# One attention and feed-forward layer on eight cores: ScalarE takes x(0)'s high part ahead of the second q weights', w_v is loaded behind w_ffn, and the unread products around x(0)'s transposes are 19 and 4

## The chip, the cores and the metric

The kernel runs on the 8 cores of one Trainium2 chip, each core with four of the 32 sequences and its own copy of the weights; no core waits for another. The metric is the device time in microseconds (us) of the slowest core. The engines are TensorE (PE, with its weight loads PEld), VectorE (DVE), ScalarE (ACT), GpSimd (POOL) and SyncE (SP), whose queue (SPq) issues every transfer.

## What is computed

The reference, cut to what matters. x is 32 x 512 x 256 in float32; there are 16 q heads and 4 k and v heads of 64.

```python
h = layernorm(x)
q, k, v = h @ wq.T, h @ wk.T, h @ wv.T
q, k = rmsnorm(q, q_norm_w), rmsnorm(k, k_norm_w)
scores = q @ k.T / 8, masked to the 128 newest keys of each query
x = x + (softmax(scores) @ v) @ wo.T
h = layernorm(x)
gate = softmax(h @ gate_w.T)                         # 8 experts
t = einsum("nh,erh->ner", h, lora_U)                 # rank 16
x = x + h @ weight.T + einsum("ne,eor,ner->no", gate, lora_V, t) / 16
```

## The kernel before

A core works on 16 tiles of 128 rows. Each large product is written in float32r as three: high part by high part, low part of the row operand by high, high by low part of the weights (`three`, lines 868 to 870). So every weight is split once: it is loaded into `w_plain`, ScalarE copies its high part (`high_weights`, line 385), and VectorE subtracts that from the plain weight to get the low part (`low_weights`, line 567). The weights come in seven pieces: 0 and 1 are the two halves of the first eight heads' q weights, 2 is k and v, 3 the other eight heads' q weights ("the second q weights"), 4 w_ffn (with gate and lora_U), 5 w_o, 6 w_v (lora_V). x goes the same way: VectorE takes its statistics and centres it (lines 587 to 601), TensorE transposes it against the identity (line 874), ScalarE copies the high part (`high_x`, line 394), VectorE the low part (`low_x`, line 613).

The work is a software pipeline written out by hand. Each engine has a function `step(T)`, and in it a fixed list of calls for different tiles: in step T, x(T) is transposed and its first q projection made, tile T - 1 gets its k, v and second q projections, tile T - 2 its scores, tile T - 3 its probabilities, and so on to the store. An engine takes its list strictly in order and waits at each entry on semaphores, so the place of a call in the list decides what stands behind it. The lists also hold the preparation of the weights, as calls under `if T == 0`, `if T == 1` and `if T == 2`: these set the order of the start. The transfers are issued in order by SyncE's `step`.

What the start looks like, on each engine: SyncE issues the weights and x (lines 246 and 238). ScalarE copies high parts as transfers land, then tile 0's q, its squares (line 431) and so on; `w_o`'s high part stands in step 1, ahead of tile 0's transposed q (line 448), and `w_ffn`'s in step 1 behind tile 0's k (line 423). VectorE makes the low parts, and sums tile 0's squares (`sum_q`, line 645) behind the low part of the k and v weights. GpSimd raises the sums to the power -0.5 (`q_power`, line 303, on eight columns), scales q (line 310) and the probabilities (line 334). TensorE begins with `keep_busy` (line 1038): products of the identity with itself into a bank that nothing reads, 14 before x(0)'s transposes and 9 behind them; each stands in the trace as two records. The transposed probabilities and tails later lie in the same memory as `w_plain`, so their first writers wait for the low parts of the weights (`weights_split`).

Of the kernel before, what the change touches and what calls it, by code (L numbers as in the profile page):

```python
# [83 lines left out]
def layer(nc, x, w_qkv, w_o, w_ffn, w_v, norm_w, out):  # L84
    ctx = ExitStack()
    with ctx:
# [145 lines left out]
        @block.sync  # L232
        def _(sp):

            def load_x(T):
                if live(T):
                    wait(sp, s_x1, done(T - WIDE))
                    sp.dma_start(xs[:, T % WIDE], x[T * P:(T + 1) * P, :]).then_inc(s_x[T % WIDE], 16)

            def store(T):  # L240
                if live(T):
                    sp.wait_ge(s_ob, done(T))
                    sp.dma_start(out[T * P:(T + 1) * P, :], ob_of(T)).then_inc(s_st[T % 2], 16)

            def load_weight(n):
                sp.dma_start(plain(n), WEIGHTS[n][0].rearrange("(c p) n -> p c n", p=P)).then_inc(s_w[n], 16)

            def load_norm_weights():
                sp.dma_start(nw[:], norm_w).then_inc(s_nwl, 16)

            def skew_values(T):
                if live(T):
                    sp.wait_ge(s_v, done(T))
                    if T == 0:
                        sp.wait_ge(s_zero, 2)
                    if live(T - 3):
                        sp.wait_ge(s_y, done(T - 3))
                    for m in range(CHUNKS):
                        own = QUARTER * (2 * m + 1)
                        sp.dma_start(v_skew[P - own:P, T % DEEP, m], v_own[0:own, T % DEEP]).then_inc(s_vs[T % DEEP], 16)  # L260
                        if slot(T) < TPS - 1:
                            sp.dma_start(v_skew[0:P - own, (T + 1) % DEEP, m], v_own[own:P, T % DEEP]).then_inc(s_vs[(T + 1) % DEEP], 16)

            def step(T):
                store(T - 12)
                skew_values(T - 7)
                if T == 0:
                    load_weight(6)
                    load_weight(1)
                    load_weight(0)  # L270
                    load_norm_weights()
                if T == 1:
                    load_weight(3)
                    load_weight(2)
                if T == 2:
                    load_weight(4)
                    load_weight(5)
                load_x(T)

            for T in range(0, TILES + 12):  # L280
                step(T)

            for n in range(2):
                sp.wait_ge(s_st[n], 16 * (TILES // 2))
# [93 lines left out]
        def _(act):  # L378

            def high_weights(n):  # L380
                if n == W_FFN:
                    act.wait_ge(s_wc, 1)
                else:
                    act.wait_ge(s_w[n], 16)
                nc.scalar.activation(WEIGHTS[n][1], plain(n), ACT.Copy, scale=1.0 / RANK if n == W_V else 1.0).then_inc(s_wh[n], 1)
# [123 lines left out]
            def step(T):  # L509
                copy_q(T - 1, 1)  # L510
                exps(T - 2, 1)
                exps(T - 2, 2)
                gate_exp(T - 6)
                square_k(T - 1)
                store_probs(T - 3, 3)
                if T == 0:
                    high_weights(1)
                    high_weights(0)
                    high_weights(6)
                    high_weights(3)  # L520
                high_x(T)
                store_probs(T - 3, 0)
                store_probs(T - 3, 2)
                store_v(T - 1)
                if T == 1:
                    high_weights(5)
                store_qT(T - 1, 0)
                high_tg(T - 6)
                high_h(T - 5)
                exps(T - 2, 3)  # L530
                if T == 0:
                    high_weights(2)
                copy_q(T, 0)
                square_q(T, 0)
                exps(T - 2, 0)
                high_y(T - 3, 0)
                high_y(T - 3, 1)
                store_kT(T - 1)
                if T == 1:
                    high_weights(4)  # L540
                square_q(T, 1)
                store_qT(T - 1, 1)
                store_probs(T - 2, 1)
# [19 lines left out]
        def _(dve):  # L563
# [208 lines left out]
            def step(T):  # L772
                if T == 2:
                    centre_ffn_weights()
                norm_k(T - 2)
                low_h(T - 6)
                if T == 1:
                    low_weights(3)
                if T == 3:
                    low_weights(4)  # L780
                x_var_eps(T - 1)
                add_x(T - 5)
                if T == 0:
                    set_masks()
                    low_weights(1)
                    norm_weights_product()
                    low_weights(0)
                x_statistics(T)
                add_x1(T - 7)
                inverse(T - 3, 3)  # L790
                if T == 1:
                    low_weights(2)
                if T == 2:
                    low_o_weights(1)
                sum_q(T - 1, 0)
                h_statistics(T - 5)
                inverse(T - 3, 0)
                x_mean_and_var(T)
                centre_x(T)
                low_y(T - 4, 0)  # L800
                low_y(T - 4, 1)
                mask_and_max(T - 2, 1)
                mask_and_max(T - 2, 2)
                mask_and_max(T - 2, 3)
                mask_and_max(T - 2, 0)
                gate_max(T - 6)
                gate_max_normed(T - 6)
                h_mean_and_var(T - 5)
                inverse(T - 2, 1)
                sum_q(T - 1, 1)  # L810
                inverse(T - 2, 2)
                gate_inverse(T - 6)
                if T == 1:
                    low_lora_weights()
                sum_k(T - 1)
                low_x(T)
                gate_t(T - 6)
                store_tails(T - 3)
                low_tg(T - 6)
                h_var_eps(T - 5)  # L820
                if T == 2:
                    low_o_weights(0)
                eps_squares(T)

            def last_tiles():
# [39 lines left out]
        def _(pe):  # L865
# [168 lines left out]
            def keep_busy(n, bank=B_Q[0]):  # L1034


                for _ in range(n):
                    nc.tensor.matmul(ps[:, bank, 0:P], ident[:], ident[:], start=True, stop=True)
# [27 lines left out]
                add_lora(c)  # L1066

            pe.wait_ge(s_const, CONSTANTS)
            keep_busy(14)

            def step(T):
                if live(T - 1):
# [63 lines left out]
                if live(T - 6):  # L1136
                    add_lora(T - 6)
                if T == 0:
                    keep_busy(9)
                if live(T):  # L1140
                    freed(pe, (s_ps[2], T - 3), (s_mm[0], T - 2), (s_qT[1], T - 2), (s_qsq[0], T - 1))
                    project_q(T, 0)
# [46 lines left out]
```

## Time and profile before

| what | before |
|---|---|
| median of 3 timed runs | 306.16 us (305.93 to 307.28) |
| profiled execution, its own time | 307.35 us |
| its span, slowest core (core 2) | 305.6 us |
| spans of the eight cores | 302.8 to 305.6 us |
| TensorE busy, core 2 | 293.9 us (96%) |
| ScalarE, GpSimd, VectorE busy | 243.2, 211.1, 203.8 us |
| chain that ended last, TensorE's share | 83% |

How to read it: the time is the span of the slowest core and what lies outside it; a span runs from the first to the last instruction of a core. Engines are busy in parallel, and a busy TensorE is not TensorE at its peak. Times in a timeline are us from the core's own start. A row of the timeline gives start, duration, engine, line, operation, what is written from what, the shape, the count, and in brackets how long the engine was idle before it and what ended that. A q behind an engine's name is its queue. The granted clock of TensorE is a share of 2.4 GHz; it has two levels, 1.0 and 0.5.

### The profile page before, as it was taken

The numbers are of one execution on the slowest core, as the hardware profiler recorded it, in microseconds if no ns is written. First come the engines' busy times: TensorE is split into PE (matmuls) and PEld (weight loads), VectorE is DVE, ScalarE is ACT, GpSimd is POOL, SyncE is SP. The second block draws the span as 40 slices with busy tenths as digits, with TensorE's granted clock in tenths as the row PEclk, the third lists the DMA queues.
The fourth block names the chain that finished last, engine by engine and source line by source line (L and its number), as shares of the span: only waits on it lengthen the run. The fifth ranks groups of instructions, "written<-read, shape, count | busy, mean of one in ns | idle before, by whom it ended". The sixth has DMA issues, their size and how long they took to land.

```text
span 305.6 us, 9177 instructions; the slowest of 8 cores (302.8 to 305.6 us)
## 1 busy us (share of the span) xinstructions
PE 293.9 (96%) x2906; PEld 259.6 (85%) x2906; DVE 203.8 (67%) x979; ACT 243.2 (80%) x840; POOL 211.1 (69%) x254
## 2 busy tenths in 40 slices
PE   6798999999999999999999999999999999999995
PEld 6666778988898988989898988989898898989984
DVE  5687767577665868577567757667566847666555
ACT  3389999888988788788888878788878878879522
POOL 5077999876968676776867676796867687663400
PEclk9799999999999999999999999999999999999999
DMA  6940100010101020110102022010101001010001
GB/s 147 295 127 20 34 3 1 25 32 0 36 4 54 0 66 9 39 32 4 53 2 71 1 61 63 2 38 3 52 3 53 2 25 31 2 38 19 0 19 53
DMA packets 11567, 11.61 MB, mean 38 GB/s; under 512 B 1664, under 2 KB 10752, under 8 KB 11520
## 3 DMA queue, kind: packets, MB, share of 16 engines
q1 hardware_dynamic: 11520, 11.03, 12.5%
q8 instruction: 24, 0.39, 0.5%
q14 instruction: 23, 0.19, 0.2%
HBM read 5.25 MB, written 2.10 MB: 24 GB/s over the span
## 4 chain that ended last, share of the span: by engine, by line
PE 83%; POOL 5%; issue 5%; DMA 2%; DVE 2%; ACT 1%; SPq 1%; POOLq 0%; ACTq 0%; DVEq 0%
PE ps L868 14%; PE ps L870 13%; PE ps L869 13%; PE ps L913 11%; PE ps L946 9%; PE ps L922 9%; PE ps L874 8%; PE ps L954 3%; DMA w_plain<-w_qkv 2%; PE ps L931 2%; POOL q_r L303 2%; POOL soft L334 1%; POOL q_raw L310 1%; PE ps L970 1%; DVE soft L662 1%
## 5 line engine op out<-in xcount | busy, mean ns | idle before, releaser
L456 ACT ACTIVATE soft<-soft,neg_max 128x160 f32<-128x160 f32 (+4 forms) x256 | 102.0, 409 | 9.6 <-DVE neg_max L662 9.6
L334 POOL TENSOR_TENSOR soft<-soft,rden 128x512 f32<-128x512 f32 x64 | 66.7, 1043 | 34.1 <-DVE rden L669 34.1
L662 DVE CUSTOM_DVE_ANT_0 soft<-ps,mask_band 128x160 f32<-128x160 f32 (+4 forms) x256 | 58.6, 299 | 18.9 <-PE ps L913 18.9
L303 POOL TENSOR_TENSOR q_r<-q_ms,minus_half 128x8 f32<-128x8 f32 x32 | 52.9, 1652 | 6.9 <-DVE q_ms L645 6.9
L456 ACT ACTIVATION_READ_ACCUMULATOR soft<-soft,neg_max 128x1 f32 x256 | 50.5, 197 | 0.0
L467 ACT ACTIVATE w_plain<-ps 128x512 f32<-128x512 f32 x64 | 37.7, 598 | 11.3 <-PE ps L922 11.3
L868 PE MATMUL ps<-wqkv_h,xT_h 128*128 128x512 f32 x96 | 40.8, 424 | 1.0 <-DVE xT_l L613 1.0
L922 PE MATMUL ps<-ident,soft 128*128 128x128 f32 x256 | 38.5, 273 | 0.7 <-POOL soft L334 0.7
L868 PE MATMUL ps<-wo_h,yT_h 128*128 128x256 f32 x128 | 38.7, 303 | 0.1
L913 PE MATMUL ps<-kT,qT 64*128 64x160 f32 (+4 forms) x512 | 38.0, 297 | 0.8 <-ACT kT L423 0.6
L870 PE MATMUL ps<-wqkv_l,xT_h 128*128 128x512 f32 x96 | 38.0, 396 | 0.0
L869 PE MATMUL ps<-wqkv_h,xT_l 128*128 128x512 f32 x96 | 37.9, 395 | 0.0
L913 PEld LDWEIGHTS ps<-kT,qT 64*128 64x128 f32 x512 | 34.3, 187 | 3.8 <-issue 3.0
L870 PE MATMUL ps<-wo_l,yT_h 128*128 128x256 f32 x128 | 36.1, 282 | 0.0
L869 PE MATMUL ps<-wo_h,yT_l 128*128 128x256 f32 x128 | 36.0, 281 | 0.0
L645 DVE TENSOR_REDUCE q_ms<-squares 128x8 f32<-128x520 f32 x32 | 21.8, 680 | 20.3 <-ACT squares L431 20.2
L310 POOL TENSOR_TENSOR q_raw<-q_raw,q_r 128x512 f32<-128x512 f32 x32 | 33.6, 1049 | 1.4
L327 POOL TENSOR_TENSOR w_plain<-soft,rden 128x128 f32<-128x128 f32 x64 | 25.0, 401 | 10.6 <-DVE rden L669 10.5
L922 PEld LDWEIGHTS ps<-ident,soft 128*128 128x128 f32 x256 | 29.9, 140 | 2.5 <-issue 1.6
L439 ACT ACTIVATE q_raw<-ps 128x512 f32<-128x512 f32 x32 | 19.5, 608 | 13.7 <-PE ps L870 13.7
L946 PEld LDWEIGHTS ps<-w_plain,v_skew 128*64 128x64 f32 x480 | 25.9, 137 | 5.1 <-issue 4.8
L946 PE MATMUL ps<-w_plain,v_skew 128*64 128x128 f32 x480 | 29.5, 276 | 0.1
(107 smaller groups left out, 656.5 us busy)
## 6 DMA issues: line engine op xcount, KB each, us to landing
v_skew<-v_own SPq DMA_DIRECT2D x28, 96.0 KB, 2.1
xs<-x SPq DMA_DIRECT2D x16, 128.0 KB, 3.4
out<-ob SPq DMA_DIRECT2D x16, 128.0 KB, 1.9
w_plain<-w_qkv SPq DMA_DIRECT2D x2, 512.0 KB, 7.6
w_plain<-w_o SPq DMA_DIRECT2D x1, 1024.0 KB, 13.1
v_skew<-v_own SPq DMA_DIRECT2D x28, 32.0 KB, 1.9
w_plain<-w_qkv SPq DMA_DIRECT2D x2, 256.0 KB, 4.6
w_plain<-w_ffn SPq DMA_DIRECT2D x1, 392.0 KB, 9.0
```

Of the source, the lines that this page charges most:

```text
L303: pool.tensor_tensor(q_r[:, T % DEEP, c], q_ms[:, T % DEEP, c], minus_half[:, 0:8], ALU.pow).then_inc(s_qr[n], 1)
L310: pool.tensor_tensor(q, q, q_r[:, T % DEEP, 8 * n:8 * n + 8].unsqueeze(2).to_broadcast([P, 8, HD]), ALU.mult).then_inc(s_qn[n], 1)
L334: pool.tensor_tensor(chunk, chunk, rden[:, T % DEEP, g].unsqueeze(3).to_broadcast([P, 2, 2, P]), ALU.mult).then_inc(s_pn[g], 1)
L456: last = nc.scalar.activation(probs, probs, ACT.Exp, bias=neg_max[:, T % DEEP, g, half, i:i + 1], scale=-1.0, accum_out=den[:, T % DEEP, g ...
L467: nc.scalar.activation(pT[:, T % 2, g].rearrange("p i e q -> p (i e q)"), ps[:, B_PT[g]], ACT.Copy).then_inc(s_ps[g], 1)
L662: last = nc.vector.tensor_tensor_reduce(soft_of(T, g, half)[:, SPAN * i + begin:SPAN * (i + 1)], ps[:, B_S[g][half], 2 * P * i + begin:2 * ...
L868: nc.tensor.matmul(out, stat_h, mov_h, start=first, stop=False, skip_group_check=onto_ended)
L869: nc.tensor.matmul(out, stat_l, mov_h, start=False, stop=False, skip_group_check=onto_ended)
L870: return nc.tensor.matmul(out, stat_h, mov_l, start=False, stop=last, skip_group_check=onto_ended)
L913: last = nc.tensor.matmul(ps[:, B_S[g][half], 2 * P * i + begin:2 * P * i + SPAN], qT[rows, T % 2, p, n], kT[rows, p, keys + begin:keys + ...
L922: last = nc.tensor.transpose(ps[:, B_PT[g], at:at + P], soft_of(T, g, half)[:, QUARTER + P * i:QUARTER + P * (i + 1)], ident[:])
L946: last = nc.tensor.matmul(ps[HD * half:HD * half + HD, B_Y + n, P * p:P * p + P], v_skew[:, T % DEEP, m, cols], pT[:, T % 2, CHUNKS * p + ...
```

## The change

It moves three things in the lists of the start and changes two counts; nothing is computed otherwise. SyncE issues w_v (128 KB) between w_ffn and w_o, no longer first. ScalarE's list has x(0)'s high part ahead of the second q weights', and w_v's high part behind w_ffn's, no longer ahead of the second q weights'. VectorE's list has w_v's low part at the end of step 2, no longer in step 1. TensorE makes 19 unread products before x(0)'s transposes and 4 behind them. VectorE's functions stand one line further down in the changed file.

```diff
--- before.py
+++ after.py
@@ -265,7 +265,6 @@
                 store(T - 12)
                 skew_values(T - 7)
                 if T == 0:
-                    load_weight(6)
                     load_weight(1)
                     load_weight(0)
                     load_norm_weights()
@@ -274,6 +273,7 @@
                     load_weight(2)
                 if T == 2:
                     load_weight(4)
+                    load_weight(6)
                     load_weight(5)
                 load_x(T)
 
@@ -516,9 +516,9 @@
                 if T == 0:
                     high_weights(1)
                     high_weights(0)
-                    high_weights(6)
+                high_x(T)
+                if T == 0:
                     high_weights(3)
-                high_x(T)
                 store_probs(T - 3, 0)
                 store_probs(T - 3, 2)
                 store_v(T - 1)
@@ -538,6 +538,7 @@
                 store_kT(T - 1)
                 if T == 1:
                     high_weights(4)
+                    high_weights(6)
                 square_q(T, 1)
                 store_qT(T - 1, 1)
                 store_probs(T - 2, 1)
@@ -810,8 +811,6 @@
                 sum_q(T - 1, 1)
                 inverse(T - 2, 2)
                 gate_inverse(T - 6)
-                if T == 1:
-                    low_lora_weights()
                 sum_k(T - 1)
                 low_x(T)
                 gate_t(T - 6)
@@ -820,6 +819,7 @@
                 h_var_eps(T - 5)
                 if T == 2:
                     low_o_weights(0)
+                    low_lora_weights()
                 eps_squares(T)
 
             def last_tiles():
@@ -1066,7 +1066,7 @@
                 add_lora(c)
 
             pe.wait_ge(s_const, CONSTANTS)
-            keep_busy(14)
+            keep_busy(19)
 
             def step(T):
                 if live(T - 1):
@@ -1136,7 +1136,7 @@
                 if live(T - 6):
                     add_lora(T - 6)
                 if T == 0:
-                    keep_busy(9)
+                    keep_busy(4)
                 if live(T):
                     freed(pe, (s_ps[2], T - 3), (s_mm[0], T - 2), (s_qT[1], T - 2), (s_qsq[0], T - 1))
                     project_q(T, 0)
```

TensorE, from its start to the first projection of tile 0 (line 1038 are the unread products, line 874 the transposes of x(0)):

```order
-L1038 MATMUL ps<-ident 128x128 x14
-L874 MATMUL ps<-ident,xc 128x128 x2
-L1038 MATMUL ps<-ident 128x128 x9
+L1038 MATMUL ps<-ident 128x128 x19
+L874 MATMUL ps<-ident,xc 128x128 x2
+L1038 MATMUL ps<-ident 128x128 x4
 L868 MATMUL ps<-wqkv_h,xT_h 128x512
 L869 MATMUL ps<-wqkv_h,xT_l 128x512
```

Five of the 23 unread products have moved ahead of the transposes.

ScalarE before, its first rows and a place in step 1 (`wqkv_h` 128x512 are pieces 1 and 0, 128x2x512 the second q weights and then k and v; `xT_h` is x(0)'s high part, `q_raw` tile 0's q; below, `kT` of tile 0, w_ffn, and the squares and transposed q of the step):

```order
L385 ACTIVATE wqkv_h<-w_plain 128x512 x2
L385 ACTIVATE wv_h<-w_plain 128x256
L385 ACTIVATE wqkv_h<-w_plain 128x2x512
L394 ACTIVATE xT_h<-ps 128x256
L385 ACTIVATE wqkv_h<-w_plain 128x2x512
L439 ACTIVATE q_raw<-ps 128x2x4x64
...
L423 ACTIVATE kT<-ps,qk_w 128x2x128
L385 ACTIVATE wffn_h<-w_plain 128x784
L431 ACTIVATE squares<-ps 128x2x4x64
L448 ACTIVATE qT<-ps 128x4x4x32
```

And with the change:

```order
L385 ACTIVATE wqkv_h<-w_plain 128x512 x2
L394 ACTIVATE xT_h<-ps 128x256
L385 ACTIVATE wqkv_h<-w_plain 128x2x512 x2
L439 ACTIVATE q_raw<-ps 128x2x4x64
...
L423 ACTIVATE kT<-ps,qk_w 128x2x128
L385 ACTIVATE wffn_h<-w_plain 128x784
L385 ACTIVATE wv_h<-w_plain 128x256
L431 ACTIVATE squares<-ps 128x2x4x64
L448 ACTIVATE qT<-ps 128x4x4x32
```

x(0)'s high part now stands right behind the first q weights, and w_v's between w_ffn's and tile 1's second squares.

VectorE before, in step 1 and at the end of step 2 (`wv_l` is w_v's low part, `k_ms` the sum of k's squares, `xT_l` x's low part, `k_n` the scaled k, `wffn_l` the low part of w_ffn):

```order
L645 TENSOR_REDUCE q_ms<-squares 128x8
L582 SCALAR_TENSOR_TENSOR wv_l<-w_plain,wv_h 128x256
L630 TENSOR_REDUCE k_ms<-squares 128x4
L613 TENSOR_TENSOR xT_l<-ps,xT_h 128x256
...
L630 TENSOR_REDUCE k_ms<-squares 128x4
L613 TENSOR_TENSOR xT_l<-ps,xT_h 128x256
L578 TENSOR_TENSOR wo_l<-w_plain,wo_h 128x1024
L623 TENSOR_SCALAR squares<-x_mv 128x20
L638 TENSOR_TENSOR k_n<-ps,k_r 128x256
L567 TENSOR_TENSOR wffn_l<-w_plain,wffn_h 128x784
```

And with the change:

```order
L646 TENSOR_REDUCE q_ms<-squares 128x8
L631 TENSOR_REDUCE k_ms<-squares 128x4
L614 TENSOR_TENSOR xT_l<-ps,xT_h 128x256
...
L631 TENSOR_REDUCE k_ms<-squares 128x4
L614 TENSOR_TENSOR xT_l<-ps,xT_h 128x256
L579 TENSOR_TENSOR wo_l<-w_plain,wo_h 128x1024
L583 SCALAR_TENSOR_TENSOR wv_l<-w_plain,wv_h 128x256
L624 TENSOR_SCALAR squares<-x_mv 128x20
L639 TENSOR_TENSOR k_n<-ps,k_r 128x256
L568 TENSOR_TENSOR wffn_l<-w_plain,wffn_h 128x784
```

w_v's low part has left step 1, and stands behind the second half of w_o's low part, ahead of tile 1's scaled k and w_ffn's low part. GpSimd's list is the same in both.

## Rows read from the trace of the kernel before

**Rows 1.** The cores: span and mean granted TensorE clock, profiled execution.

```profile
core 1: 304.3 us, clock 1.000
core 2: 305.6 us, clock 0.994
core 3: 302.8 us, clock 0.999
...
core 6: 305.3 us, clock 0.993
```

**Rows 2.** Timeline, TensorE, core 2: start, us, engine, line, operation, count, idle before.

```profile
2.50 5.16 PE L1038 MATMUL ps<-ident 128*128 128x128 f32 x28 [2.50 <-POOL bar_earlier L352]
9.80 0.69 PE L874 MATMUL ps<-ident,xc 128*128 128x128 f32 x2 [2.14 <-DVE xc L601]
10.28 3.51 PE L1038 MATMUL ps<-ident 128*128 128x128 f32 x18
13.55 0.48 PE L868 MATMUL ps<-wqkv_h,xT_h 128*128 128x512 f32 x1
```

**Rows 3.** Timeline of TensorE, core 3, the same four.

```profile
2.49 6.29 PE L1038 MATMUL ps<-ident 128*128 128x128 f32 x28 [2.49 <-POOL bar_earlier L352]
8.62 0.42 PE L874 MATMUL ps<-ident,xc 128*128 128x128 f32 x2
8.87 2.17 PE L1038 MATMUL ps<-ident 128*128 128x128 f32 x18
10.80 0.48 PE L868 MATMUL ps<-wqkv_h,xT_h 128*128 128x512 f32 x1
```

**Rows 4.** Timeline of VectorE, core 2.

```profile
8.71 0.43 DVE L587 BATCH_NORM_STATS2 x_stats<-xs 128x6 f32<-128x256 f32 x1 [0.43 <-DMA xs<-x]
...
11.65 0.42 DVE L613 TENSOR_TENSOR xT_l<-ps,xT_h 128x256 fp32r<-128x256 f32 x1 [1.90 <-ACT xT_h L394]
...
13.60 1.21 DVE L567 TENSOR_TENSOR wqkv_l<-w_plain,wqkv_h 128x1024 fp32r<-128x1024 f32 x1
16.36 0.69 DVE L645 TENSOR_REDUCE q_ms<-squares 128x8 f32<-128x520 f32 x1 [1.55 <-ACT squares L431]
...
18.05 0.41 DVE L582 SCALAR_TENSOR_TENSOR wv_l<-w_plain,wv_h 128x256 fp32r<-128x256 f32 x1
```

**Rows 5.** Timeline of ScalarE, core 2.

```profile
10.29 1.06 ACT L385 ACTIVATE wqkv_h<-w_plain 128x1024 fp32r<-128x1024 f32 x1 [2.43 <-DMA w_plain<-w_qkv]
11.25 0.37 ACT L394 ACTIVATE xT_h<-ps 128x256 fp32r<-128x256 f32 x1
...
18.94 1.92 ACT L385 ACTIVATE wo_h<-w_plain 128x2048 fp32r<-128x2048 f32 x1
```

**Rows 6.** Timeline of SyncE's queue, core 2.

```profile
0.74 0.38 SPq L246 DMA_DIRECT2D w_plain<-w_v  x1
...
5.41 0.97 SPq L246 DMA_DIRECT2D w_plain<-w_o  x1
```

**Rows 7.** DMA issues, core 2: KB each, us to landing.

```profile
w_plain<-w_o SPq DMA_DIRECT2D x1, 1024.0 KB, 13.1
```

**Rows 8.** Timeline of ScalarE, cores 1 and 6, where w_o's high part starts.

```profile
18.43 1.92 ACT L385 ACTIVATE wo_h<-w_plain 128x2048 fp32r<-128x2048 f32 x1 [1.08 <-DMA w_plain<-w_o]
...
18.36 1.92 ACT L385 ACTIVATE wo_h<-w_plain 128x2048 fp32r<-128x2048 f32 x1 [1.58 <-DMA w_plain<-w_o]
```

**Rows 9.** Windows, core 6: stretch, PE, PEld, DVE, ACT, POOL, PEclk, DMA, GB/s.

```profile
25.00:26.00 1.00, 1.00 (x13) 1.00 (x10) 0.73 (x9) 1.00 (x7) 0.86 (x1) 0.50 0.08 25
```

**Rows 10.** Timeline of ScalarE, core 2, tile 0's first exponential.

```profile
26.13 0.38 ACT L456 ACTIVATE soft<-soft,neg_max 128x96 f32<-128x96 f32 x1 [0.40 <-DVE neg_max L662]
```

**Rows 11.** Timelines of VectorE and GpSimd, core 2.

```profile
29.98 1.22 DVE L578 TENSOR_TENSOR wo_l<-w_plain,wo_h 128x1024 fp32r<-128x1024 f32 x1
...
30.78 1.90 POOL L303 TENSOR_TENSOR q_r<-q_ms,minus_half 128x8 f32<-128x8 f32 x1
```

**Rows 12.** Instructions of line 303, core 2: ns min/median/max, first and last start.

```profile
L303 POOL TENSOR_TENSOR q_r<-q_ms,minus_half x32: 1635/1639/1902, 17.1 to 263.2; 128x8 f32<-128x8 f32 x32
```

## Prediction

> **What bounds the kernel now.** The time is that of the slowest core, so I read the cores first. Core 3 ends at 302.8, cores 2 and 6 at 305.6 and 305.3 [rows 1], though all eight do the same work. TensorE's timeline shows where core 2 loses it. Its 14 unread products (28 records) end at 2.50 + 5.16 = 7.66, then it stands for 2.14 until x(0) is centred, and the two transposes and the nine unread products behind them take 0.69 and 3.51 [rows 2]. On core 3, which had no gap there, the same work takes 0.42 and 2.17 [rows 3]: a record there costs 2.17 / 18 = 0.12. The first projection starts at 13.55 and at 10.80, and what follows keeps step: 305.6 - 13.55 = 292.05 and 302.8 - 10.80 = 292.0. So a microsecond in the first 14 is a microsecond at the end, until another gate takes over.
>
> Next I read the two engines that feed the projection, on core 2. VectorE has x(0) at 8.71, takes its low part only at 11.65 after a wait of 1.90 for ScalarE, ends the low part of the kv weights at 13.60 + 1.21 = 14.81, and sums tile 0's first q squares at 16.36 [rows 4]. ScalarE waits 2.43 for the second q weights' transfer and takes x(0)'s high part behind them, at 11.25 [rows 5], though the transposes ended at 9.80 + 0.69 = 10.49. That costs nothing yet: x(0)'s low part is ready at 12.07, and TensorE is in its unread products until 13.55.
>
> The second gate is w_o. SyncE issues it at 5.41 [rows 6], it lands 13.1 later [rows 7], so at 18.5, and ScalarE, which takes everything in its written order, turns to its high part at 18.94: 0.4 to spare. Cores 1 and 6 have none: they wait 1.08 and 1.58 for w_o and start it at 18.43 and 18.36 [rows 8]. From there core 1 needs 304.3 - 18.43 = 285.9 and core 6 305.3 - 18.36 = 286.9. The 1.0 between them goes with core 6's granted clock, which stands at 0.50 (1.2 GHz) in the stretch at 25 [rows 9].
>
> The profiled execution took 307.35 for a span of 305.6, so 1.75 lies outside. The median of the timed runs, 306.16, less 1.75 is 304.4: what a core needs that waits for w_o at full clock.
>
> **The change part by part.**
>
> *w_v leaves the front of SyncE's queue.* Its slot there is 0.38 long [rows 6], and everything up to w_ffn is issued, and so lands, about 0.4 earlier: x(0) at 8.3 instead of 8.71. w_v is now issued right ahead of w_o. w_o therefore keeps both its slot and the bytes ahead of it: I take its landing as unchanged. If the engines that carry it fall out of step otherwise, 0.4 either way is the bound (the slot).
>
> *19 and 4 unread products.* 23 in all, as before, so TensorE's work is the same; five of them now stand ahead of the transposes. On core 2 ten more records end at 7.66 + 10 x 0.12 = 8.9; x(0) comes 0.4 earlier, so its transposes start at 9.80 - 0.4 = 9.4. The gap shrinks from 2.14 to 0.5, and I expect the clock to stay up. On core 3 the records end at 8.78 + 1.2 = 10.0, where the transposes had begun at 8.62: there the change costs over a microsecond at this place.
>
> *x(0)'s high part ahead of the second q weights'.* Core 2: transposes 9.4 to 9.8 (core 3's 0.42), high part to 10.2 (0.37), low part to 10.65 (0.42); the four unread products are over by then (8 x 0.12 = 1.0 after 9.8, so 10.8 at the latest). The first projection starts at about 10.7, not 13.55. But the second q weights' high part now waits for the transposes: 10.2 to 11.25 (1.06), their low part to 12.5 (1.21), and behind x(1)'s statistics (0.43) the kv weights' low part to 14.1 (1.21). The sum of squares, which queues behind it on VectorE, starts at 14.1 instead of 16.36: 2.2 earlier, not 2.8. Core 3 by the same steps: transposes done 10.4, low part of x(0) 11.2, weights 11.85 and 13.05, kv 14.7. Its sum stood 2.8 behind the projection (16.36 - 13.55), at 13.6; it loses 1.1 and would end at 303.9. Without any other gate core 2 would end at 305.6 - 2.2 = 303.4.
>
> *w_o then decides.* On core 2 ScalarE would reach w_o at 18.94 - 2.2 = 16.7, and waits there 1.8 for 18.5. Behind it on ScalarE stand tile 0's q copy, tile 1's squares and k's copy, all of which TensorE's scores need. With core 1's 285.9 core 2 ends at 18.5 + 285.9 = 304.4. Cores 1 and 6 start w_o where they do now; without a clock drop core 6 too would be at 304.3.
>
> *w_v's high part moves to behind w_ffn's.* What it frees at the front was idle time. At its new place it costs as much as another 256 columns, 0.37 [rows 5]. Tile 0's first exponential had 0.40 of idle time ahead of it [rows 10], which hides it on core 2, and squares and q copy of tile 1, which it delays, have 0.40 less to spare. Bounds: 0, and 0.37 on a core whose ScalarE is already late from w_o. I take 0, since core 2's row is that of the slowest core.
>
> *w_v's low part moves from tile 1's step to the end of tile 2's.* At the old place 0.41 of VectorE [rows 4] go; the sum of k's squares behind it waits for ScalarE anyway. At the new place it stands between w_o's second low part (29.98 to 31.2) and k's scaling, the centred w_ffn's low part and a run of statistics. Beside it GpSimd runs a power on eight columns that took 1.90 [rows 11] where the median of 32 is 1.64 [rows 12]: this one, alone of those shown, was held 0.26, and it began while w_o's low part ran. So the new product costs between 0, if the power gets through as soon as w_o's part is over or GpSimd has slack there, and 0.41, if the power is held to the end of this one too and nothing behind it has slack. I take 0, as the power is already waiting when the new product begins, and keep 0.41 for the range and as a rival. The Trainium skill, "SBUF — State Buffer", section "SBUF: two separate sides", says that GpSimd and a VectorE operation with two SBUF inputs share a port pair that one of them holds for its whole instruction; the 0.26 agrees with it, and if the pair went to VectorE twice running the sum would be 306.6.
>
> *The sum*, against the profiled execution: slowest span 304.4 + 1.75 = 306.15, so 306.2; that is 1.2 under the profiled 307.35, but level with the median 306.16, whose slowest core already ended by w_o.
>
> **The rivals.**
>
> *w_o lands early (faster).* If no core's w_o is late in the timed executions, the start decides: slowest 303.9 (core 3's sum) + 1.75 = 305.7, 0.5 under the median. For: core 3 shows no loss to w_o, with the same 292.0 from its projection as core 2. Against: w_o's bytes and slot stay, and the median equals a w_o-bound core. If moreover the first products go on every core as on core 2 (28 records in 5.16, not 6.29), core 3's place gains 1.1 and the slowest would be at 302.8 + 1.75 = 304.6 or less.
>
> *The clock falls behind the wait for w_o (slower).* The earlier TensorE gets through its first projections, the longer it stands for w_o: 0.4 to spare become 1.8 of waiting on core 2, and cores 1 and 6 wait longer too. Where the clock then falls as on core 6, the core needs 286.9: 18.5 + 286.9 + 1.75 = 307.2. It decides if one late core of eight is hit. With w_v's high part unhidden, 0.37, and its low part holding GpSimd, 0.41, it is 307.9. For: core 6 was hit at a wait of 1.58. Against: core 1, at 1.08, was not, and the median runs show none.
>
> *w_v's low part holds the power (slower by little).* 306.15 + 0.41 = 306.6 on every core. For: the row at 1.90. Against: a power waits once, and the operation behind w_o's low part there today lets it through.
>
> *The gap stays.* If ten more records don't keep core 2's clock up, it ends as before w_o's gate allows, near 305.6 or 307.3 in time; this is counted with the rival before.
>
> **How the numbers follow.** 0.5% of 306.16 is 1.5, about what a measurement of this kernel tells from no change: under 304.6 is faster, over 307.7 slower. The forecast, w_o-bound at full clock, 305.9 to 306.4: 0.36; the same with the power held, 306.5 to 306.8: 0.13. w_o early, 305.0 to 305.8: 0.18, and with early clocks under 304.6: 0.05. Clock falls, 307.0 to 307.9: 0.28, of which 0.08 end over 307.7. So faster 0.05, slower 0.08, the rest 0.87 no change. The range leaves out the early clocks, the top of the last case and the low end of the second: 305.1 to 307.6.
>
> **What would show it.** Right: no idle gap over 1 ahead of x(0)'s transposes on any core, and their clock at full; first projections at 10 to 11.3; the low parts of the second q and kv weights some 1.2 apart right behind x(0)'s; ScalarE waiting 1 to 2 for w_o on the late cores, w_o still landing at 16 to 18.5; slowest core's span less its w_o start at 285.9 (286.9 with a clock of 0.50). The power beside w_v's low part still at 1.90: port free; at 2.3: held. Wrong: w_o landing before 16.5 everywhere, a slowest core that has no wait for w_o, or a span under 303.

## The result, and the profile after

The changed kernel is slower: median 308.64 us (306.96 to 309.03, 18 runs) against 307.19 (305.93 to 308.17, 18 runs) for the kernel before beside it, ratio 1.0051, 95% interval [1.0036, 1.0066]. The forecast was 306.2, no change, and the time lies outside the range of 305.1 to 307.6. The profiled execution took 308.67 for a span of 306.9, so 1.77 lies outside. Some executions of several kernels ran some per cent longer, with cores of one die or both at a much lower clock (the kernel before up to 345.97), and the medians, ratios and counts of cores below are taken without them.

The cores of the changed kernel (span, mean granted TensorE clock) answer to [rows 1]:

```profile
core 2: 302.1 us, clock 1.000
core 3: 305.9 us, clock 0.989
...
core 5: 304.0 us, clock 1.000
core 6: 306.9 us, clock 0.989
```

Two cores have a lowered clock and are 1.9 and more behind every other one. Core 2, the slowest before, is now the fastest. Before, its clock had fallen at the start, behind the gap of 2.14: it stood at 0.50 from 9.8 to 13. Its start now went as planned; these rows of TensorE's timeline answer to [rows 2] (the last is the first projection):

```profile
2.49 6.15 PE L1038 MATMUL ps<-ident 128*128 128x128 f32 x38 [2.49 <-POOL bar_earlier L352]
8.48 0.40 PE L874 MATMUL ps<-ident,xc 128*128 128x128 f32 x2
8.72 1.06 PE L1038 MATMUL ps<-ident 128*128 128x128 f32 x8
9.81 0.50 PE L868 MATMUL ps<-wqkv_h,xT_h 128*128 128x512 f32 x1
```

The gap of 2.14 is gone and the projection starts at 9.81, not 13.55. The late cores are others. ScalarE's timeline, first cores 3 and 5 where w_o's high part starts, then core 6 up to tile 1's transposed q; the first three answer to [rows 8]:

```profile
17.57 1.92 ACT L385 ACTIVATE wo_h<-w_plain 128x2048 fp32r<-128x2048 f32 x1 [1.38 <-DMA w_plain<-w_o]
...
18.11 1.92 ACT L385 ACTIVATE wo_h<-w_plain 128x2048 fp32r<-128x2048 f32 x1 [1.19 <-DMA w_plain<-w_o]
...
18.56 1.92 ACT L385 ACTIVATE wo_h<-w_plain 128x2048 fp32r<-128x2048 f32 x1 [2.02 <-DMA w_plain<-w_o]
...
22.17 0.88 ACT L385 ACTIVATE wffn_h<-w_plain 128x784 fp32r<-128x784 f32 x1
22.91 0.43 ACT L385 ACTIVATE wv_h<-w_plain 128x256 fp32r<-128x256 f32 x1
23.22 0.62 ACT L431 ACTIVATE squares<-ps 128x512 f32<-128x512 f32 x1
23.70 0.62 ACT L448 ACTIVATE qT<-ps 128x512 f32<-128x512 f32 x1
```

From w_o's start core 5 needs 304.0 - 18.11 = 285.9, as core 1 did before. Core 6 needs 306.9 - 18.56 = 288.3 and core 3 305.9 - 17.57 = 288.3. The 2.4 between them is the clock. TensorE's timeline, core 6 and then core 5, from the transposes of tile 0's second q half (line 874) through its scores (line 913) to the next projection:

```profile
21.99 0.66 PE L874 MATMUL ps<-ident,q_raw 128*128 128x128 f32 x4 [1.09 <-ACT squares L431]
22.58 0.71 PE L913 MATMUL ps<-kT,qT 64*128 64x96 f32 x8
24.46 2.83 PE L913 MATMUL ps<-kT,qT 64*128 64x32 f32 x24 [1.17 <-ACT qT L448]
27.22 0.79 PE L868 MATMUL ps<-wqkv_h,xT_h 128*128 128x512 f32 x1
...
22.33 0.63 PE L874 MATMUL ps<-ident,q_raw 128*128 128x128 f32 x4 [1.04 <-POOL q_raw L310]
22.89 0.71 PE L913 MATMUL ps<-kT,qT 64*128 64x96 f32 x8
24.02 1.55 PE L913 MATMUL ps<-kT,qT 64*128 64x32 f32 x24 [0.42 <-ACT qT L448]
25.51 0.50 PE L868 MATMUL ps<-wqkv_h,xT_h 128*128 128x512 f32 x1
```

TensorE waits twice here, the second time for the transposed q, which on ScalarE stands behind w_o's, w_ffn's and w_v's high parts. On core 5 the first wait ends late, with GpSimd's scaled q, and 0.42 is left of the second; on core 6 it ends with ScalarE's squares, and the second is 1.17. The same 24 score products then take 2.83 instead of 1.55. The windows of that stretch, cores 6 and 5 (columns as in [rows 9]):

```profile
24.50:31.30 6.80, 6.80 (x36) 5.72 (x36) 3.43 (x29) 4.21 (x20) 2.25 (x3) 0.50 0.00 1
...
24.50:31.30 6.80, 5.74 (x43) 4.46 (x42) 6.31 (x38) 6.75 (x31) 4.95 (x5) 1.00 0.12 36
```

Core 6 runs all 6.8 at 0.50 (1.2 GHz), core 5 at 1.00. At half speed 6.80 does what 3.40 do at full; core 5 got 5.74 done. 5.74 - 3.40 = 2.34, the 2.4 of above. In the kernel before, core 6 had 0.50 only from 24.6 to 28.0, behind a second wait of 0.87:

```profile
23.96 2.27 PE L913 MATMUL ps<-kT,qT 64*128 64x32 f32 x24 [0.87 <-ACT qT L448]
```

Each run lists its cores' mean clocks. I call a core lowered at 0.995 or less. In the changed kernel that is 44 of 144 cores (18 runs), and in every run the slowest core is one of them. Of the 44, 25 have a mean of 0.991 or less, as cores 3 and 6 have with their 6.8 at half clock, and 19 have 0.993 or 0.994, as core 6 had before with 3.4. In the runs of the kernel before beside the experiments it is 30 of 680, and 26 of these are of the second kind; a fall at the start, as on core 2, is counted there too. So the change made falls both more frequent and longer.

The fall also splits the times of the kernel before. Of those 85 runs, the 59 without a lowered core took 305.69 to 306.65, the 26 with one 307.12 to 308.75. Of its 18 runs beside the changed kernel, 10 lie over 307.1.

### The profile page after: what moved, and what is told of

It reads as the page before. It is cut to its first block, busy times and chain, and to the rows that moved or that the text cites. A ratio compares the mean times of both kernels' runs of the same rounds, so it can differ in the third digit from the quotient of the medians.

```text
span 306.9 us, 9177 instructions; the slowest of 8 cores (302.1 to 306.9 us)
## 1 busy us (share of the span) xinstructions
PE 296.8 (97%) x2906; PEld 261.1 (85%) x2906; DVE 204.4 (67%) x979; ACT 243.2 (79%) x840; POOL 211.7 (69%) x254
## 4 chain that ended last, share of the span: by engine, by line
PE 83%; DMA 4%; POOL 4%; issue 4%; ACT 2%; SPq 2%; DVE 1%; POOLq 0%; ACTq 0%; DVEq 0%
PE ps L868 14%; PE ps L870 13%; PE ps L869 13%; PE ps L913 11%; PE ps L946 9%; PE ps L922 9%; PE ps L874 8%; DMA w_plain<-w_o 4%; PE ps L954 3%; PE ps L931 2%; POOL soft L334 1%; SPq L246 1%; POOL q_r L303 1%; PE ps L970 1%; POOL q_raw L310 0%
## 5 line engine op out<-in xcount | busy, mean ns | idle before, releaser
L868 PE MATMUL ps<-wqkv_h,xT_h 128*128 128x512 f32 x96 | 41.5, 432 | 0.4 <-DVE wqkv_l L568 0.2
L913 PE MATMUL ps<-kT,qT 64*128 64x160 f32 (+4 forms) x512 | 39.4, 304 | 1.8 <-ACT qT L448 1.2
L913 PEld LDWEIGHTS ps<-kT,qT 64*128 64x128 f32 x512 | 35.6, 193 | 4.9 <-issue 4.1
L688 DVE COPY w_plain<-ps 128x512 f32<-128x512 f32 x16 | 11.1, 692 | 26.0 <-PE ps L931 26.0
## 6 DMA issues: line engine op xcount, KB each, us to landing
w_plain<-w_o SPq DMA_DIRECT2D x1, 1024.0 KB, 12.2
```

The lines of the kernel that those rows point to most:

```text
L868: nc.tensor.matmul(out, stat_h, mov_h, start=first, stop=False, skip_group_check=onto_ended)
L913: last = nc.tensor.matmul(ps[:, B_S[g][half], 2 * P * i + begin:2 * P * i + SPAN], qT[rows, T % 2, p, n], kT[rows, p, keys + begin:keys + ...
```

## The experiments

Each ratio is against the kernel before on the same chip, and none of these kernels leaves anything out of the computation. The kernel before stood at 306.24 beside e1, e2, e3 and e5 (6 lowered cores of 240), at 306.40 beside e4, e9, e10 and e11, on another chip (15 of 248), and at 306.43 beside e13 to e16, on a third (9 of 192). As times fall into two groups, a median can jump from one to the other; the ratio isn't the quotient of the medians.

| kernel | w_v issued | w_v's high part | lowered cores | median us | ratio, 95% interval |
|---|---|---|---|---|---|
| changed | ahead of w_o | behind w_ffn's | 44 of 144 | 308.64 | 1.0051 [1.0036, 1.0066] |
| e2, start alone | first | early | 3 of 88 | 306.04 | 0.9996 [0.9975, 1.0017] |
| e1, w_v alone | ahead of w_o | behind w_ffn's | 16 of 72 | 308.06 | 1.0054 [1.0036, 1.0072] |
| e9 | first | behind w_ffn's | 13 of 88 | 307.58 | 1.0013 [0.9988, 1.0039] |
| e5 | ahead of w_o | ahead of w_o's | 17 of 96 | 307.74 | 1.0033 [1.0008, 1.0058] |
| e4 | behind w_o | behind w_ffn's | 21 of 96 | 308.10 | 1.0032 [1.0007, 1.0058] |
| e11 | behind w_o | step 2 | 14 of 96 | 306.71 | 1.0008 [0.9982, 1.0034] |
| e10, made twice | ahead of w_o | behind w_ffn's | 30 of 56 | 309.03 | 1.0067 [1.0045, 1.0089] |
| e3, filled | ahead of w_o | behind w_ffn's | 2 of 96 | 306.79 | 1.0022 [1.0007, 1.0036] |
| e13, x(3) held | ahead of w_o | behind w_ffn's | 3 of 96 | 305.22 | 0.9966 [0.9948, 0.9985] |
| e14, e2 held | first | early | 0 of 72 | 305.47 | 0.9963 [0.9948, 0.9978] |
| e15, before held | first | early | 3 of 80 | 306.14 | 0.9993 [0.9976, 1.0011] |
| e16, w_v held too | behind w_o's landing | step 2 | 0 of 48 | 305.19 | 0.9951 [0.9932, 0.9969] |

**The two halves of the change, e1 and e2.** e1 has only w_v's three moves:

```diff
                 if T == 0:
-                    load_weight(6)
                     load_weight(1)
...
                     load_weight(4)
+                    load_weight(6)
...
                     high_weights(0)
-                    high_weights(6)
...
                     high_weights(4)
+                    high_weights(6)
...
-                if T == 1:
-                    low_lora_weights()
...
                     low_o_weights(0)
+                    low_lora_weights()
```

> The kernel before with w_v's three moves alone (load behind w_ffn, high part behind w_ffn's, low part at the end of step 2); x(0)'s high part stays behind the second q weights', unread products stay 14 and 9. Theory (the longer wait for w_o lets TensorE's clock halve on more cores, and that comes from the earlier start): the first projection stays near 13 on a core with a gap, the waits for w_o stay at 0 to 1.6, one core of eight or none has a lowered clock, 306.5 to 307.5 against 307.2 before. Rival (w_v's 0.43 on ScalarE behind w_ffn's, where tile 1's transposed q is late, is what starves TensorE): clock halved for 6.8 on the cores that wait over 1 for w_o, 308.0 to 308.7.

e2 has only the rest of the diff (x(0)'s high part, 19 and 4):

> The kernel before with the two changes at the start alone (x(0)'s high part ahead of the second q weights', unread products 19 and 4); w_v stays first in the queue, its high part ahead of the second q weights', its low part in step 1. Theory (the earlier start lengthens the wait for w_o): ScalarE waits 0.5 to 1.6 for w_o as in the changed kernel less up to 0.8 (w_v's high part and slot at the start), cores that wait over 1 halve their clock, 307.5 to 308.5. Rival (w_v's high part in the late stretch starves TensorE): no more halved clocks than before, w_o at full clock decides, 305.9 to 306.8.

The theory fell here, and the rival's times came: the start by itself costs nothing (0.9996, 3 lowered cores of 88), and w_v's moves by themselves cost what the whole change does (1.0054). The rival of e1 went too far in one thing: of the three cores that wait over 1 for w_o in its profiled execution, only the one that waits 1.94 fell. On cores without the gap at the start, e2 moves the first projection little (10.0 to 11.5; before 10.8 to 12.0 but for core 2), so their waits for w_o stay at 1.01 or less.

**Is it the clock? e3.**

```diff
+                if T == 2:
+                    keep_busy(4, 3)
...
                     transpose_q(T - 2, 1)
...
                     scores(T - 2, 1)
+                if T == 2:
+                    keep_busy(4, 3)
```

> The changed kernel with four unread products more ahead of the transposes of tile 0's second q half in step 2 and four behind its scores, into a bank that nothing reads then; they stand where TensorE waits 1.09 and 1.17 on core 6. Theory (2.4 us of the slowest core are lost to halved clocks that begin in these waits): granted clock at 1.0 from 22 to 31 on all or nearly all cores, slowest span 304.3 to 305.3, time 306.0 to 307.0. Rival (the time is lost in the wait for w_o itself, whatever the clock): 308.6 or, with up to 1 us of added products on the path, 309.6.

The time came as the theory had it (306.79); the slowest span, 305.7, is over its 305.3. Core 5 of e3 waited longer for w_o than any core above, 2.27. Its timelines (ScalarE, then TensorE) and its window:

```profile
18.72 1.92 ACT L385 ACTIVATE wo_h<-w_plain 128x2048 fp32r<-128x2048 f32 x1 [2.27 <-DMA w_plain<-w_o]
...
20.66 1.05 PE L1038 MATMUL ps<-ident 128*128 128x128 f32 x8
22.15 0.66 PE L874 MATMUL ps<-ident,q_raw 128*128 128x128 f32 x4 [0.44 <-ACT squares L431]
22.74 0.72 PE L913 MATMUL ps<-kT,qT 64*128 64x96 f32 x8
23.39 1.16 PE L1038 MATMUL ps<-ident 128*128 128x128 f32 x8
24.63 1.55 PE L913 MATMUL ps<-kT,qT 64*128 64x32 f32 x24
```

```profile
22.00:29.00 7.00, 6.20 (x56) 5.13 (x56) 5.41 (x41) 6.90 (x27) 4.31 (x5) 1.00 0.01 1
```

The clock stayed at 1.00, the 24 products took 1.55, and core 5 ended at 304.5, 285.8 behind w_o's start. So the wait for w_o is paid once, as predicted; what the change costs beyond it is the clock. The filling isn't free: the four cores that don't wait for w_o need 293.5 to 295.0 from their first projection, against 292.3 on those of the changed kernel. That fits e3's staying over the kernel before.

**Which of w_v's moves? e9, e5, e4, e11, e10.** e9 issues w_v first again and leaves its high part late:

```diff
+    load_weight(6)
     load_weight(1)
...
     load_weight(4)
-    load_weight(6)
     load_weight(5)
```

> The changed kernel with w_v issued first in the queue again, its high part still behind w_ffn's and its low part at the end of step 2. Theory (slot and high part add up): x(0) and the projections 0.4 later than in the changed kernel, waits for w_o 0.4 shorter, TensorE's late gaps 0.3 longer than with the start's change alone; lowered clocks between the two, 5 to 15 of 88, 306.3 to 307.8. Rival (w_v's slot ahead of w_o is all, for instance because its bytes delay w_o): 306.1 as with the start's change alone. Other rival (the high part is all): 308.0 to 308.7.

TensorE's timeline from the same transposes, core 4 of e2 and then cores 4 and 6 of e9 (an edit shifts the line numbers behind it, here by one):

```profile
22.01 0.63 PE L875 MATMUL ps<-ident,q_raw 128*128 128x128 f32 x4 [0.89 <-POOL q_raw L310]
22.56 2.40 PE L914 MATMUL ps<-kT,qT 64*128 64x96 f32 x32
```

```profile
22.67 0.63 PE L874 MATMUL ps<-ident,q_raw 128*128 128x128 f32 x4 [1.16 <-POOL q_raw L310]
23.23 0.72 PE L913 MATMUL ps<-kT,qT 64*128 64x96 f32 x8
24.36 1.55 PE L913 MATMUL ps<-kT,qT 64*128 64x32 f32 x24 [0.41 <-ACT qT L448]
...
21.95 0.66 PE L874 MATMUL ps<-ident,q_raw 128*128 128x128 f32 x4 [0.46 <-ACT squares L431]
22.54 0.72 PE L913 MATMUL ps<-kT,qT 64*128 64x96 f32 x8
24.42 2.82 PE L913 MATMUL ps<-kT,qT 64*128 64x32 f32 x24 [1.17 <-ACT qT L448]
```

Without w_v's high part ahead of it, the transposed q comes in time: the 32 score products run through. With it, TensorE stands a second time even where the first wait ended with GpSimd, 0.41. Where the first ended with ScalarE, the second is 1.17, and the clock halves. Both the count (13 of 88) and the time are as the theory had them.

e5 keeps the queue of the change and takes w_v's high part while ScalarE waits for w_o:

```diff
+    high_weights(6)
     high_weights(5)
...
     high_weights(4)
-    high_weights(6)
```

> The changed kernel with w_v's high part taken ahead of w_o's on ScalarE, in the time in which ScalarE waits for w_o, instead of behind w_ffn's. Theory (both the wait and the 0.43 behind it starve TensorE): w_o's high part starts as before on the late cores (w_v lands about 0.4 ahead of it), tile 1's transposed q comes 0.43 earlier, TensorE's gap ahead of its scores falls from 1.17 to about 0.75 on core 6, fewer cores with a halved clock, 306.5 to 307.6. Rival (only the wait for w_o counts): as many halved clocks as in the changed kernel, 308.4 to 308.7.

So the high part isn't all either: 17 of 96 cores are lowered without it, and the time is 0.1 over the theory's range. Issued later, w_v lets x(0) and the other weights land earlier while w_o lands no earlier (17.7 on average), and the wait for w_o grows, to 2.92 on core 2, which was halved.

e4 swaps the two transfers:

```diff
-    load_weight(6)
     load_weight(5)
+    load_weight(6)
```

> The changed kernel with w_o issued ahead of w_v, nothing else. Theory (what counts is how long TensorE stands between w_o's landing and its own arrival, and w_v's slot in the queue and its 0.43 on ScalarE each add to it): w_o lands about 0.3 to 0.4 earlier against the start of the projections, the waits for it fall to those of the kernel with the start's change alone (0 to 1.0), but w_v's high part is still in the late stretch; lowered clocks on 3 to 10 cores of 88, 306.0 to 307.0. Rival (w_v's high part behind w_ffn's is enough by itself): as many lowered clocks as in the changed kernel, over 20 of 88, 308.0 to 308.7.

The theory missed here, by its step on w_o: issue plus landing, averaged over the eight cores, is 17.5, in the changed kernel 17.1. Core 4 is the worst; its timelines of SyncE's queue and of ScalarE, and its row of the DMA issues (KB, us to landing):

```profile
4.57 1.23 SPq L246 DMA_DIRECT2D w_plain<-w_o  x1
...
19.00 1.92 ACT L385 ACTIVATE wo_h<-w_plain 128x2048 fp32r<-128x2048 f32 x1 [2.25 <-DMA w_plain<-w_o]
```

```profile
w_plain<-w_o SPq DMA_DIRECT2D x1, 1024.0 KB, 14.4
```

4.57 + 14.4 = 19.0, where ScalarE starts. The rival's time and nearly its count came (308.10; 21 of 96, where over 20 of 88 were asked), though not because the high part is enough by itself, as e5 and e9 show.

e11 is e4 with the high part out of that stretch as well:

```diff
     copy_q(T - 1, 1)
+    if T == 2:
+        high_weights(6)
     exps(T - 2, 1)
...
     high_weights(4)
-    high_weights(6)
```

> The changed kernel with w_o issued ahead of w_v and w_v's high part taken at the beginning of step 2, ahead of tile 0's exponentials, instead of behind w_ffn's. Theory (slot and high part both gone from the stretch before tile 0's second scores, and x(0) still 0.4 earlier): w_o lands about 0.4 earlier than before, lowered clocks on 0 to 4 of 88 cores, slowest span 303.6 to 304.2, time 305.4 to 306.0, under the kernel before by 0.1 to 0.3%. Rival (the first exponentials have no slack, so 0.4 of ScalarE shows): 306.2 to 306.6.

It misses theory and rival: 306.71 with 14 of 96 lowered, where 0 to 4 of 88 were expected. w_o came no earlier here either (mean 17.3). The second wait of its core 7, which waits 1.99 for w_o, is back at 0.87, and the clock stays up:

```profile
24.05 1.55 PE L914 MATMUL ps<-kT,qT 64*128 64x32 f32 x24 [0.87 <-ACT qT L448]
```

e10 doubles the late cost (the copy is read by nothing):

```diff
     nc.scalar.activation(WEIGHTS[n][1], plain(n), ACT.Copy, scale=1.0 / RANK if n == W_V else 1.0).then_inc(s_wh[n], 1)
+    if n == W_V:
+        nc.scalar.activation(spare[:], plain(n), ACT.Copy, scale=1.0 / RANK)
```

> The changed kernel with w_v's high part made a second time, into a buffer that nothing reads, right behind the first: ScalarE's cost in the late stretch is doubled, the queue and the start are those of the changed kernel. Theory (both add up to TensorE's wait): TensorE's gaps ahead of tile 0's second scores 0.3 longer on every late core, more cores with a halved clock than in the changed kernel (44 of 144), 308.6 to 309.2. Rival (w_v's work on ScalarE is hidden, only the wait for w_o counts): as many halved clocks as in the changed kernel, 308.3 to 308.7.

TensorE's second wait, core 5 of e10, is 1.48 where it was 1.17:

```profile
24.68 2.83 PE L916 MATMUL ps<-kT,qT 64*128 64x32 f32 x24 [1.48 <-ACT qT L451]
```

Lowered cores in order: neither move 3%, high part late 15%, slot late 18% (e5) and 15% (e11), both 22% (e1, e4) and 31% (changed), high part twice 54%. The two moves add up, as far as counts from different chips can be compared; the intervals of e9 and e11 take in no change, so the times by themselves don't show it.

The profiled executions show how. I take the kernel before, the changed one and all others but e3, and look at TensorE between 20 and 32, at its two waits around the transposes of tile 0's second q half, on 13 times 8 cores:

| first wait ended by | second wait, for the transposed q | cores | clock fell |
|---|---|---|---|
| GpSimd's scaled q | 0 to 0.72 | 88 | 0 |
| ScalarE's squares | 0.87 | 6 | 2 |
| ScalarE's squares | 1.17 to 1.18 | 6 | 6 |
| ScalarE's squares | 1.48 (e10) | 3 | 3 |
| ScalarE's squares, after 2.31 (e5) | none | 1 | 1 |

Where GpSimd ends the first wait, no clock fell, even behind a first wait of 1.17. Where ScalarE does, the core came late from w_o (it had waited 1.08 to 2.92), and each copy of w_v's high part lengthens its second wait by 0.3: from 0.87, where two of six fell, to 1.17 and more, where all nine did. The place in the queue decides how many cores are so late: 2 of 24 with w_v first, 14 of 48 with w_v behind w_ffn or w_o, none of 32 in e13 to e16 below. It is one execution per kernel.

**Taking the wait away, e13 to e16.** SyncE holds back what comes behind x(2). That is four transfers of 128 KB until w_o has landed, x(3) to x(6), and not the five that I expected: x(2) is still issued right behind w_o, and x(7) wasn't issued before w_o's landing anyway (19.12 against 18.5 on core 6 of the changed kernel):

```diff
+    if T == 3:
+        sp.wait_ge(s_w[W_O], 16)
     load_x(T)
```

> The changed kernel, where SyncE waits for w_o's landing before it issues x(3) and what follows (five transfers of 128 KB, today issued right behind w_o from 7.05 on and in flight beside it). Theory (the halved clocks come from the wait for w_o, and w_o shares the transfer engines with those 640 KB, worth up to 2.2 us at the 290 GB/s of that stretch): w_o lands at 15 to 16.5, ScalarE waits 0 to 0.4 for it, lowered clocks on 0 to 6 of 96 cores, slowest span 302.8 to 304.0 (projection at 9.8 to 11.1 and 292.3 behind it), time 304.5 to 305.8. Rival (transfers land in order, what is behind w_o costs it nothing): w_o lands at 17.2 as before, 308.6.

First core 6 of the changed kernel, then core 2 of e13, the slowest there: SyncE's queue (of e13 ScalarE too), and each time behind it the row of the DMA issues for w_o.

```profile
6.29 0.71 SPq L246 DMA_DIRECT2D w_plain<-w_o  x1
7.05 5.53 SPq L238 DMA_DIRECT2D xs<-x  x5
```

```profile
w_plain<-w_o SPq DMA_DIRECT2D x1, 1024.0 KB, 12.2
```

```profile
5.80 0.59 SPq L246 DMA_DIRECT2D w_plain<-w_o  x1
6.43 11.24 SPq L238 DMA_DIRECT2D xs<-x  x5
...
16.93 1.92 ACT L387 ACTIVATE wo_h<-w_plain 128x2048 fp32r<-128x2048 f32 x1
```

```profile
w_plain<-w_o SPq DMA_DIRECT2D x1, 1024.0 KB, 10.1
```

The second row of e13 takes together x(2), issued at 6.43, and the four that were held until 15.91. There w_o lands at 5.80 + 10.1 = 15.9, before ScalarE comes to it. Over the eight cores it lands at 16.37 on average instead of 17.13, 0.76 earlier and well under the 2.2 that I had put as the most. Five of eight cores don't wait for it, three wait 0.5 to 0.9, more than expected. The same changed kernel is now 0.34% faster than the one before. The other three:

> The kernel with the change's start alone (x(0)'s high part ahead, 19 and 4; w_v as in the kernel before), and x(3) and what follows held back until w_o has landed. Theory: no core waits for w_o, no lowered clocks, projection 0.4 later than in the changed kernel, slowest span 303.0 to 304.0, time 304.8 to 305.8. Rival (in order): 306.1 as without the hold.

> The kernel before, and x(3) and what follows held back until w_o has landed. Theory: w_o is no gate any more, and the start's own gap (2.14 on one core of eight) decides the slowest core: 303.2 to 305.6, time 305.0 to 307.0, so 0 to 0.4% under the kernel before and over the start's change with the same hold. Rival (in order): 306.3.

> The changed kernel with w_v issued behind w_o's landing, ahead of x(3), both held back until then, and w_v's high part at the beginning of step 2. Theory: w_o lands earliest of all (768 KB fewer beside or ahead of it, up to 2.6 us), no waits for it, no lowered clocks, slowest span 302.4 to 303.5, time 304.2 to 305.3, the lowest of the four. Rival (a new wait: w_v's high part stands on ScalarE for w_v's landing at 18 to 19, and the exponentials behind it): nothing of it before 24, so no loss; rival (in order): 306.7.

The times came out as expected, but that e16 (305.19) can't be told from e13 (305.22), nor e15's from its rival's 306.3; that no core of e15 waits for w_o any more speaks for the theory. One core each of e14 and e16 still waits, 0.46 and 1.12, where none was expected. The means of w_o's landing are 16.35 (e2 without the hold 16.98), 16.29 (before 17.21) and 16.0. With w_o out of the way, the start's part of the change is worth something: e14 stands at 0.9963, e15 at 0.9993. e16 has the lowest ratio here, 0.49% under the kernel before, with no lowered core.

## Why the prediction was wrong

**The start, right.** No gap ahead of x(0)'s transposes, the low parts right behind x(0)'s, the first projection at 9.8 to 10.9; on core 2 0.9 earlier than worked out (9.81 for 10.7).

**w_o's landing unchanged, right.** The mean is 17.2 before and 17.1 after, and the late cores wait 0.5 to 2.0. In the three kernels with w_v first it is 16.9 to 17.2, in the changed kernel and the six others that hold nothing back 17.1 to 17.7; a few tenths may lie there, which wasn't settled.

**"What a core needs that waits for w_o at full clock", right as a price, wrong as the likeliest case.** Cores 0, 1, 5 and 7 need 285.9, and at that price core 6 would have ended at 18.56 + 285.9 = 304.5, or 306.2 in time. But the sum took it for the slowest core, and this is the step that failed. The time belongs to the slowest of eight. With 44 of 144 cores lowered, no core is lowered in (100/144) to the 8th = 5% of runs, if cores fall independently, and in none of the 18 here. I had put 0.28 on a fall of the clock, as if one core decided. The trace of before showed one core of the two that waited for w_o with a halved clock, and "the median runs show none" misread the times: the profiled 307.35 and one of the three timed runs, 307.28, lie with the runs that have a lowered core.

**The clock-fall rival, right mechanism, price too small.** It stood at 286.9, from a core that ran 3.4 at half clock. The two halved cores of the profiled execution run 6.8 and need 288.3: 18.56 + 288.3 + 1.77 = 308.6. By their mean clocks 25 of the 44 lowered cores are of this kind. What makes it 3.4 or 6.8 stays open: it isn't the length of the second wait alone, as core 6 of e5 ran some 6.8 at half clock behind 0.87 and core 1 of e4 some 3.4 behind 1.17.

**w_v's high part "I take 0", wrong.** I looked for its cover ahead of tile 0's exponential [rows 10], which stands behind the transposed q. What it delays first is that transposed q, for which TensorE is already waiting on a core late from w_o. It moves it by about 0.3 (the squares start 23.22 - 22.91 = 0.31 behind it), makes a wait of 0.41 where there was none, and adds to the chance of a halved clock (e9, e10, and the table of the two waits). The bound of 0.37 as plain time was beside the point, as what follows costs 2.4.

**w_v's low part "I take 0", right.** VectorE has it behind w_o's, and GpSimd's power beside them (core 2) answers to [rows 11]:

```profile
27.69 0.42 DVE L583 SCALAR_TENSOR_TENSOR wv_l<-w_plain,wv_h 128x256 fp32r<-128x256 f32 x1
...
27.36 1.90 POOL L303 TENSOR_TENSOR q_r<-q_ms,minus_half 128x8 f32<-128x8 f32 x1
```

1.90 as before, though the power begins beside the end of w_o's part (26.56 + 1.21 = 27.77) and goes on beside the whole of w_v's: the second product doesn't hold it further. The Trainium skill, "SBUF — State Buffer", section "SBUF: two separate sides", has the pair go to one of the two for a whole instruction; the row agrees as far as one product delayed the power and the next didn't.

## What to carry to other kernels

A wait taken from an engine that runs ahead is not free where TensorE stands in it: look at what its clock does behind the wait, and price a fall by the work not done in the halved stretch (5.74 - 6.80 / 2 here), not by the mildest case seen. Turn a rate per core into one for the slowest of eight before giving it a chance. Ask of work that is moved into "idle" time what stands next behind it on that engine on the latest core, and before reordering what waits for a large transfer, look for traffic behind it that can be held back.

## Not expected of the hardware

Issuing w_o earlier, ahead of w_v, didn't make it land earlier (17.5 on average in e4, 17.1 in the changed kernel), while holding back 512 KB that were issued behind it did, by 0.76 (17.13 to 16.37 in e13); the pairs e2 and e14, before and e15 show 0.63 and 0.92. Each mean is of eight cores in one execution. The Trainium skill, "DMA: Bandwidth & Descriptors", section "Two DMAs through the same engine are not ordered", says that within one queue of one engine descriptors start in order but are pipelined, and that nothing orders DMAs across the 16 engines. The runs agree as far as transfers issued later ran beside w_o and delayed it. That a later one lands first isn't shown: on core 6 of the changed kernel w_o lands at 6.29 + 12.2 = 18.5 and x(2), issued right behind it, at 18.9. Which engines the later transfers took from w_o, and why the earlier issue gained nothing, wasn't measured.
